# One transfer in place of two for rows of maxima and stores of parts, and a new placing of all steps

**Trace summary.** The page is one execution under the profiler, slowest core; times in us unless marked ns, Lnnn a source line. Parts: engine busy times, 40 slices in busy tenths (PEclk is TensorE's granted clock), DMA queues, the critical chain, the costliest instruction groups (busy, mean ns, idle before and its releaser), DMA issues.

```text
span 1014.7 us, 13732 instructions
## 1 busy us (share of the span) xinstructions
PE 945.7 (93%) x4113; PEld 354.6 (35%) x4113; DVE 605.8 (60%) x2060; ACT 581.5 (57%) x1140; POOL 475.6 (47%) x873
## 2 busy tenths in 40 slices
PE   6987887778999999999999999999999999999996
PEld 2221231222334333333334333343233334544443
DVE  3586988995667557667577557756766634433100
ACT  4665866565656565656666575656565555444332
POOL 5144756555545355536455555536444544232210
PEclk8987999889999999999999999999999999999999
DMA  2312310112111210301131110310000110110200
GB/s 61 108 54 74 110 46 25 46 35 67 33 53 37 78 44 3 93 33 52 32 78 39 53 43 20 84 45 30 23 22 2 42 53 11 42 53 1 73 21 10
DMA packets 42305, 46.45 MB, mean 46 GB/s; under 512 B 7804, under 2 KB 31599, under 8 KB 40879
## 3 DMA queue, kind: packets, MB, share of 16 engines
q1 hardware_dynamic: 42230, 45.57, 15.9%
HBM read 37.40 MB, written 7.73 MB: 44 GB/s over the span
## 4 chain that ended last, share of the span: by engine, by line
PE 80%; DVE 10%; issue 3%; POOL 2%; DMA 2%; SPq 1%; ACT 1%; POOLq 0%; DVEq 0%; ACTq 0%
PE ps L870 77%; DVE biased L1201 5%; PE ps L881 2%; DMA q_stack<-max_parts 1%; DMA x_row<-shares 1%; PE ps L1000 1%; SPq L564 1%; DVE den L1299 0%; DVE den L1301 0%; SPq L572 0%; DVE x_res L1168 0%; PE ps L978 0%; POOL probs L687 0%; PE ps L1035 0%; ACT normed_a L797 0%
## 5 line engine op out<-in xcount | busy, mean ns | idle before, releaser
L1201 DVE CUSTOM_DVE_ANT_0 biased<-ps,band 128x512 bf16<-128x512 f32 x512 | 329.4, 684 | 190.9 <-PE ps L870 190.3
L687 POOL TENSOR_TENSOR probs<-probs,near 128x128 f32<-128x128 f32 x512 | 241.2, 479 | 277.9 <-ACT probs L784 271.0
L784 ACT ACTIVATE probs<-ps 128x512 f32<-128x512 f32 x512 | 276.2, 600 | 33.3 <-PE ps L870 32.5
L840 ACT ACTIVATE hidden<-ps 128x512 f32<-128x512 f32 x256 | 152.7, 596 | 241.0 <-PE ps L870 240.1
L870 PE MATMUL ps<-hidden,w 128*128 128x512 f32 x512 | 276.6, 622 | 0.0
L870 PE MATMUL ps<-x_share,w 128*128 128x512 f32 x512 | 264.1, 598 | 6.7 <-issue 4.7
L870 PE MATMUL ps<-k_stack,q_stack 60*128 60x512 bf16 x512 | 164.2, 395 | 20.7 <-DVE maxima L1201 20.3
L870 PE MATMUL ps<-q_stack,k_stack 62*128 62x512 bf16 x512 | 161.7, 393 | 8.1 <-DMA q_stack<-max_parts 7.2
L870 PE MATMUL ps<-probs,v_aug 128*18 128x512 f32 x1024 | 139.1, 616 | 0.8 <-POOL probs L687 0.8
L870 PEld LDWEIGHTS ps<-x_share,w 128*128 128x128 f32 x512 | 94.2, 191 | 110.5 <-issue 100.4
L698 POOL TENSOR_TENSOR x_share<-x_row,h_t_d 128x512 f32<-128x512 f32 x64 | 81.8, 1278 | 100.6 <-DMA x_row<-shares 56.1
(11 more groups left out here) (234 smaller groups left out, 920.6 us busy)
## 6 DMA issues: line engine op xcount, KB each, us to landing
x_row<-shares SPq DMA_DIRECT2D x64, 256.0 KB, 3.8
qk_parts_dram<-qk_parts SPq DMA_DIRECT2D x84, 64.0 KB
q_stack<-qk_parts_dram SPq DMA_DIRECT2D x42, 128.0 KB
k_stack<-qk_parts_dram SPq DMA_DIRECT2D x42, 128.0 KB
w<-in_w SPq DMA_DIRECT2D x16, 256.0 KB, 3.8
x_in<-in_x SPq DMA_DIRECT2D x8, 256.0 KB, 2.8
q_stack<-max_parts SPq DMA_DIRECT2D x128, 2.0 KB
x_attn<-in_x SPq DMA_DIRECT2D x8, 256.0 KB, 4.6
```

The costliest lines, as they stand in the source:

```text
L687: pool.tensor_tensor(block_, block_, near[:, head(g, r), :], ALU.mult).then_inc(S["near_done"], 1)
L784: act.activation(probs[:, step % 2, r, :], ps[:, bank_of_exp(UNITS * b + v), :], ACT.Exp, scale=SLOPES[head(step // NT, r)]).then_inc(S["e ...
L840: act.activation(hidden[:, n % 2, :], ps[:, bank_of_block(k), :], ACT.Relu).then_inc(S["hidden_s"], 1)
L1201: dve.tensor_tensor_reduce(biased[:, u % 4, :], ps[:, bank_of_max(UNITS * b + u), :], band[:, (NT - 1 - i) * P:(NT - 1 - i) * P + SEQ], 1. ...
```

**Timings so far.**

| | before |
|---|---|
| time, median of 3 | 1017.87 us |
| the profiled execution's own time / its span | 1016.51 / 1014.7 us |
| TensorE matmuls busy | 945.7 us (93%) |
| VectorE busy | 605.8 us (60%) |
| ScalarE busy | 581.5 us (57%) |
| GpSimd busy | 475.6 us (47%) |
| issues of rows of maxima / stores of parts / stack loads | 128 / 84 / 84 |

**Computes.**

```python
x = x + _layernorm(_L0_attn_ref(_layernorm(x), ...))   # attention with a bias by distance
x = x + _layernorm(_L0_ffn_ref(_layernorm(x), ...))    # base product and 8 gated LoRA experts
x = x + _layernorm(_L1_attn_ref(_layernorm(x), ...))   # WKV scan along the sequence
x = x + _layernorm(_L1_ffn_ref(_layernorm(x), ...))    # 8 experts, the best 2 kept
...
q, k, v = jnp.split(qkv, 3, axis=-1)
scores = jnp.einsum('bhid,bhjd->bhij', q, k) / scale
scores = scores + _alibi_bias(N_HEADS, seq_len, M_SLOPE, x.dtype)[None]
attn = jax.nn.softmax(scores, axis=-1)
out = jnp.einsum('bhij,bhjd->bhid', attn, v)
```

**Change tried.** A row of maxima goes out for both halves of the heads in one transfer, so that a group has two transfers in place of four; the semaphore counts follow. A store of parts covers all 128 partitions, and the layout in memory has the heads of both halves next to each other for each feature. The places of nearly all steps are others: of the tables, those that concern the first batches are shown.

```diff
     2: [
-        (-30.25, "load_x"), (-22, "stats_a"), (-20.8, "norm_a"), (-18.3, "ht_a"), (-14.75, "q_mm"), (-12.42, "k_mm"),
-        (-10.66, "split_rest"), (-9.5, "split_mid"), (-8.86, "split_low"), (-8.72, "store_parts"), (-6.24, "v_mm"),
-        (20, "load_skip")],
+        (-28.3, "load_x"), (-24.2, "stats_a"), (-21.85, "norm_a"), (-19.2, "ht_a"), (-14.55, "q_mm"),
+        (-12.37, "k_mm"), (-10.72, "split_rest"), (-9.62, "split_mid"), (-9.16, "split_low"), (-7.63, "store_parts"),
+        (-5.31, "v_mm"), (20, "load_skip")],
     3: [
-        (-39, "load_x"), (-29.29, "stats_a"), (-24.76, "norm_a"), (-20.81, "ht_a"), (-16.92, "q_mm"),
+        (-37.9, "load_x"), (-29.19, "stats_a"), (-26.41, "norm_a"), (-20.06, "ht_a"), (-17.47, "q_mm"),
...
 STACKS_OF = {
     1: [
-        -10.1, -9.67, -9.41, -9.2, -6.89, -6.37, -5.4, -4.82, -4.37, -3.92, -3.75, -2],
+        -9.95, -7.37, -7.3, -7.12, -6.88, -5.99, -4.88, -3.12, -2.79, -2.3, -2.21, -1.38],
...
-            in_rows = [t["parts"][i].rearrange("k p n -> (k p n)").rearrange("(two k d h n) -> two k d h n", two=2, k=3, d=DH, n=SEQ)
+            in_rows = [t["parts"][i].rearrange("k p n -> (k p n)").rearrange("(k d two h n) -> two k d h n", two=2, k=3, d=DH, n=SEQ)
                        for i in range(2)]
+
+            in_heads = [t["parts"][i].rearrange("k p n -> (k p n)").rearrange("(k d h n) -> k h d n", k=3, d=DH, n=SEQ)
+                        for i in range(2)]
...
                         sp.wait_ge(S[made], at(b, i + 1, 2))
-                        for half in range(2):
-                            sp.dma_start(in_rows[i][half, PLACES[i][part]].rearrange("d h n -> h d n"),
-                                         qk_parts[i][HALF * half:HALF * half + HALF, part, :]
-                                         ).then_inc(S["low_stored" if part == 2 else "parts_stored"], 16)
+                        sp.dma_start(in_heads[i][PLACES[i][part]],
+                                     qk_parts[i][:, part, :]).then_inc(S["low_stored" if part == 2 else "parts_stored"], 16)
...
             def max_rows(b, g):
                 sp.wait_ge(S["misc_free"], use("max_t", b, g) + 1)
-                for par in range(2):
-                    for k in range(2):
-                        row = HALF * par + MAX_ROW + k
-                        sp.dma_start(q_stack[row:row + 1, b % 2, 2 * g:2 * g + 2, :].rearrange("k h (i c) -> k (h i) c", c=P),
-                                     max_parts[2 * NT * par:2 * NT * par + 2 * NT, k, :]).then_inc(S["mrow"], 16)
+                for k in range(2):
+
+                    rows = q_stack[MAX_ROW + k:HALF + MAX_ROW + k + 1:HALF, b % 2, 2 * g:2 * g + 2, :]
+                    sp.dma_start(rows.rearrange("two h (i c) -> two (h i) c", c=P), max_parts[:, k, :]
+                                 ).then_inc(S["mrow"], 16)
```

More of the change, by code:

```diff
@@ L65 @@
 PREPARE = [
-    (-19.8, "load_x"), (-18.52, "stats_a"), (-16.04, "norm_a"), (-14.94, "ht_a"), (-14.17, "q_mm"), (-13.51, "k_mm"),
-    (-12.94, "split_rest"), (-11.5, "split_mid"), (-11.46, "split_low"), (-10.7, "store_parts"), (-9.43, "v_mm"),
+    (-21.15, "load_x"), (-19.1, "stats_a"), (-18.1, "norm_a"), (-14.19, "ht_a"), (-13.52, "q_mm"), (-12.4, "k_mm"),
+    (-12.13, "split_rest"), (-10.77, "split_mid"), (-10.57, "split_low"), (-10.48, "store_parts"), (-9.18, "v_mm"),
     (20, "load_skip")]
@@ L73 @@
     1: [
-        (-43.55, "load_x"), (-19.6, "stats_a"), (-15.6, "norm_a"), (-14.44, "ht_a"), (-14, "q_mm"), (-12.82, "k_mm"),
-        (-12.34, "split_rest"), (-11.24, "split_mid"), (-11.14, "split_low"), (-10.42, "store_parts"), (-9.6, "v_mm"),
-        (20, "load_skip")],
-    2: [
-        (-30.25, "load_x"), (-22, "stats_a"), (-20.8, "norm_a"), (-18.3, "ht_a"), (-14.75, "q_mm"), (-12.42, "k_mm"),
-        (-10.66, "split_rest"), (-9.5, "split_mid"), (-8.86, "split_low"), (-8.72, "store_parts"), (-6.24, "v_mm"),
-        (20, "load_skip")],
@@ L81 @@
-    3: [
-        (-39, "load_x"), (-29.29, "stats_a"), (-24.76, "norm_a"), (-20.81, "ht_a"), (-16.92, "q_mm"),
-        (-16.88, "k_mm"), (-13.49, "split_rest"), (-12.81, "split_mid"), (-11.96, "split_low"),
-        (-11.63, "store_parts"), (-2.11, "v_mm"), (20, "load_skip")],
-    4: [
-        (-21.15, "load_x"), (-17.95, "stats_a"), (-17.55, "norm_a"), (-15.05, "ht_a"), (-14.43, "q_mm"),
-        (-13.24, "k_mm"), (-12.37, "split_rest"), (-9.76, "split_mid"), (-9.53, "split_low"), (-8.31, "store_parts"),
-        (-7.13, "v_mm"), (20, "load_skip")]}
+        (-43.5, "load_x"), (-22.3, "stats_a"), (-17.25, "norm_a"), (-14.54, "ht_a"), (-13.79, "q_mm"),
@@ new lines @@
+        (-12.31, "k_mm"), (-12.24, "split_rest"), (-11.68, "split_mid"), (-10.88, "split_low"),
+        (-10.03, "store_parts"), (-8.26, "v_mm"), (20, "load_skip")],
+    2: [
+        (-28.3, "load_x"), (-24.2, "stats_a"), (-21.85, "norm_a"), (-19.2, "ht_a"), (-14.55, "q_mm"),
+        (-12.37, "k_mm"), (-10.72, "split_rest"), (-9.62, "split_mid"), (-9.16, "split_low"), (-7.63, "store_parts"),
+        (-5.31, "v_mm"), (20, "load_skip")],
+    3: [
+        (-37.9, "load_x"), (-29.19, "stats_a"), (-26.41, "norm_a"), (-20.06, "ht_a"), (-17.47, "q_mm"),
+        (-16.63, "k_mm"), (-15.27, "split_rest"), (-13.34, "split_mid"), (-13.05, "split_low"),
+        (-11.68, "store_parts"), (-2.58, "v_mm"), (20, "load_skip")],
@@ L89 @@
+    4: [
+        (-18.75, "load_x"), (-16.42, "stats_a"), (-14.45, "norm_a"), (-13.18, "ht_a"), (-12.81, "q_mm"),
+        (-12.01, "k_mm"), (-11.83, "split_rest"), (-10.71, "split_mid"), (-10.59, "split_low"),
+        (-10.07, "store_parts"), (-6.8, "v_mm"), (20, "load_skip")]}
 CHAIN = [
-    (23.95, "heads_all"), (24.65, "attn_mm"), (25, "res_a"), (25.7, "stats_b"), (25.8, "norm_b"), (26.65, "lora_t"),
-    (26.9, "route"), (27, "outer"), (27.8, "outer_t"), (29, "lora_mm"), (29.39, "stats_bo"), (29.85, "res_b"),
@@ L92 @@
[L92 to L95, removed]
+    (23.85, "heads_all"), (24.7, "attn_mm"), (25.15, "res_a"), (25.5, "stats_b"), (25.9, "norm_b"), (26.6, "lora_t"),
@@ new lines @@
+    (26.9, "route"), (27.2, "outer"), (27.8, "outer_t"), (28.95, "lora_mm"), (29.59, "stats_bo"), (29.8, "res_b"),
+    (30.51, "stats_c"), (31.52, "norm_c"), (33.14, "wkv_t"), (33.14, "delta"), (33.57, "mix_k"), (34.93, "wkv_k"),
+    (35, "mix_v"), (35.22, "wkv_v"), (35.62, "mix_r"), (35.82, "wkv_r"), (36.06, "wkv_num"), (36.34, "wkv_gate"),
+    (37.12, "wkv_mul"), (37.57, "wkv_out"), (38.15, "stats_co"), (38.89, "res_c"), (39.43, "stats_d"),
+    (40.17, "norm_d"), (40.95, "moe_t"), (42.38, "gate"), (42.5, "share"), (43.6, "share_t")]
@@ L96 @@
 CHAIN_OF = {
     0: [
[L98 to L102, removed]
@@ L103 @@
-        (39.74, "stats_d"), (40.02, "norm_d"), (41.27, "moe_t"), (42.17, "gate"), (42.54, "share"),
-        (42.77, "share_t")],
-    1: [
[L106 to L112, removed]
@@ L113 @@
-    7: [
[L114 to L120, removed]
+        (23.9, "heads_all"), (25.3, "attn_mm"), (26.3, "res_a"), (27.25, "stats_b"), (28.3, "norm_b"),
@@ new lines @@
+        (28.9, "lora_t"), (29.25, "route"), (29.7, "outer"), (30.11, "outer_t"), (30.26, "lora_mm"),
+        (30.65, "stats_bo"), (30.9, "res_b"), (31.09, "stats_c"), (32.15, "norm_c"), (32.4, "wkv_t"),
+        (32.66, "delta"), (33.18, "mix_k"), (33.31, "wkv_k"), (33.36, "mix_v"), (34.65, "wkv_v"), (34.67, "mix_r"),
+        (35.01, "wkv_r"), (35.2, "wkv_num"), (35.96, "wkv_gate"), (36.41, "wkv_mul"), (37.4, "wkv_out"),
+        (38.08, "stats_co"), (39.5, "res_c"), (39.82, "stats_d"), (40.2, "norm_d"), (41.62, "moe_t"), (41.74, "gate"),
@@ new lines @@
+        (42.58, "share"), (43.16, "share_t")],
+    1: [
+        (23.85, "heads_all"), (23.94, "attn_mm"), (24.37, "res_a"), (24.89, "stats_b"), (25.73, "norm_b"),
+        (26.6, "lora_t"), (26.83, "route"), (27.11, "outer"), (27.69, "outer_t"), (29.08, "lora_mm"),
+        (29.38, "stats_bo"), (29.94, "res_b"), (30.89, "stats_c"), (31.25, "norm_c"), (32.63, "wkv_t"),
+        (32.95, "delta"), (33.23, "mix_k"), (33.95, "wkv_k"), (33.97, "mix_v"), (34.24, "wkv_v"), (34.97, "mix_r"),
+        (35.37, "wkv_r"), (35.57, "wkv_num"), (35.61, "wkv_gate"), (38.16, "wkv_mul"), (38.92, "wkv_out"),
+        (39.11, "stats_co"), (39.57, "res_c"), (40.16, "stats_d"), (40.59, "norm_d"), (41.76, "moe_t"),
+        (43.24, "gate"), (43.69, "share"), (44.75, "share_t")],
@@ new lines @@
+    7: [
+        (23.85, "heads_all"), (24.05, "attn_mm"), (25.3, "res_a"), (25.85, "stats_b"), (26.35, "norm_b"),
+        (26.9, "lora_t"), (27.4, "route"), (27.7, "outer"), (28.45, "outer_t"), (28.9, "lora_mm"),
+        (30.15, "stats_bo"), (30.9, "res_b"), (31.35, "stats_c"), (31.82, "norm_c"), (32.33, "wkv_t"),
+        (33.24, "delta"), (33.75, "mix_k"), (33.9, "wkv_k"), (34.16, "mix_v"), (35.38, "wkv_v"), (35.8, "mix_r"),
+        (36.69, "wkv_r"), (37.71, "wkv_num"), (37.8, "wkv_gate"), (38.67, "wkv_mul"), (38.77, "wkv_out"),
```

(40 more changed lines are left out.)

**Effect.** The kernel now needs 1.3% less time.

| | before | after |
|---|---|---|
| time, median of 4 (range) | 1017.33 us (1014.98 to 1018.51) | 1002.80 us (1002.58 to 1007.47) |
| ratio after to before, 95% interval | | 0.9867 (0.9849 to 0.9885) |
| the profiled execution's own time / its span | 1016.51 / 1014.7 us | 1002.81 / 1001.0 us |
| mean granted clock of TensorE in that execution | 0.975 | 0.987 |
| issues of rows of maxima / stores of parts | 128 / 84 | 64 / 42 |

The kernel became 14.5 us faster. The busy time of stretches of the kernel after comes first; its columns are those of the earlier trace rows.

What follows compares the result with a forecast made beforehand. The prediction took TensorE as the bound from 240 us, with slack before. From 1017.87 us it took 6 us for the stall and 2 us for the new placing, giving about 1010 us, range 1002 to 1017.

Steps and rivals of the forecast that it cites:

- TensorE is the bound from 240 us on, so the gain lies before: From 240 us TensorE is busy 128.92 of 130 us, so SyncE's issues cannot matter; slack lies before, 45.70 of 65 us busy.
- The stall of 6.96 us near 84 us comes from the x load that holds SyncE, and 6 us of it are gained: Group 2's rows go out behind a held x load and seven stack loads; TensorE idles until 90.91 us; 6 us removed.
- Two issues in place of four shorten that stall by about 1.35 us: At group 2's rows of maxima, issued from 80.78 us in 2.70 us, halving the issues saves about 1.35 us.
- In the other groups, earlier rows bring nothing, since the waits for rows come to 7.2 us, 7.0 of them this one: Outside the one stall, earlier rows of maxima gain nothing, as that stall is 7.0 of 7.2 us of waits.
- The stores save six issues a batch, off the path: In each batch the stores of parts need six fewer issues, off the path, so no time was counted for them.
- The new places bring about 2 us more between 110 and 240 us: From 110 to 240 us the new placing gains about 2 us, an estimate, as VectorE's busy time there is unchanged.
- The rival, that the stack loads put off would come too late: Later stack loads land after batch 1's first maxima, one of two ways to end slower, about 1023 us; slower had chance 0.14.

**Why the prediction came out as it did.**

The main cause of the measured outcome is SyncE's queue, at two places. About half of the gain is what the rows of maxima hold up behind them in it: with two issues in place of four for each group and nothing else changed, the kernel took 1009.51 us beside 1016.12 us (ratio 0.9935, 0.9919 to 0.9951), and with two idle transfers put back behind each pair 1015.69 us beside 1016.92 us. Whether it is the time of issuing or the traffic of the transfers that holds up the rest was not separated. About half is one load, that of batch 3's x, which waited in the queue for batch 2's normalization with stack loads behind it: moved by one number, alone, it gave 1010.85 us beside 1017.00 us (0.9949, 0.9929 to 0.9968). The new transfers and that one number together gave 0.9869 (0.9848 to 0.9889), and the whole change 0.9867 (0.9849 to 0.9885).

The direction and the range held: 1010 us was forecast, 1002 to 1017, and 1002.80 us was measured, at the very edge of the range. The gain was put at 7.9 us and was 14.5 us. Step by step:

- **TensorE is the bound from 240 us on, so the gain lies before.** Nearly right. The lead over the kernel before, read from the start of VectorE's copies of the maxima, is 18.4 us at the start of batch 3 and 13.2 us at the last copy of batch 7. That nothing from SyncE matters later was too strong: in batch 3 TensorE waits 1.98 us for the experts' shares in the kernel before, and 0.59 us with the rows halved alone.
- **The stall of 6.96 us near 84 us comes from the x load that holds SyncE, and 6 us of it are gained.** Right in mechanism; that the size fits is partly luck. In the changed kernel the lead grows by 6.0 us from group 1 to group 3 of batch 0, and moving that load alone gained 6.2 us (3.3 to 7.2 us by the interval). But with the load moved alone only 3.1 us are won between these groups, since a wait of 3.02 us for group 1's rows is left, and in the changed kernel the 6.0 us are what is left after a new wait of 3.92 us, told under the rival below.
- **Two issues in place of four shorten that stall by about 1.35 us.** Wrong. With the new transfers and the old places the stall stayed at 7.12 us: the stack loads stood ahead of the rows, and when the rows were issued mattered little. The packets of the trace show it: the rows' 32 packets of 256 bytes all go between 87.73 and 88.11 us, and from 81 us until then two packets of the stack loads are in flight at nearly any moment. The Trainium skill says in "DMA: Bandwidth & Descriptors", section "Two DMAs through the same engine are not ordered", that within one queue of one engine descriptors start in order. The trace fits it: those rows were all issued by 79.54 us, behind seven stack loads, and released TensorE at 88.81 us.
- **In the other groups, earlier rows bring nothing, since the waits for rows come to 7.2 us, 7.0 of them this one.** This is the step that failed, and it made the sum too small by about 6.6 us. The row was read rightly, and TensorE hardly waits for rows elsewhere. But a shorter stay in a queue serves what stands behind it. The two idle transfers behind each pair of rows show this: they left the rows issued as early, and took back all but 1.2 us. The waits for the experts' shares, which do stand behind the rows, fell by 1.0 and 1.4 us with the rows halved. The Trainium skill, in "DMA: Bandwidth & Descriptors", section "Issuing engines are not separate DMA queues", calls the time to initiate a transfer usually small relative to the transfer itself. The trace agrees transfer by transfer: the issue of a row of shares takes 0.43 us, and it lands 3.8 us later (medians in the kernel before). But here one engine issues everything in order, so the issues add up for what stands behind: a pair of spare issues near 226 us is 1.36 us, and 32 such pairs undid nearly all of the 6.6 us.
- **The stores save six issues a batch, off the path.** Borne out: all new transfers took 1009.79 us and the rows alone 1009.51 us, each beside its own runs of the kernel before, with ratios 0.9928 and 0.9935. Beside the moved x load the new transfers do more: with that load alone moved, 3.02 us of waiting for group 1's rows were left, and none together with the new transfers, where the first four stack loads go out 4.9 us earlier. From group 1 to group 3 of batch 0 the lead then grows by 9.0 us in place of 3.1 us. How much of this is the stores was not tested by itself, and by the medians of the runs the two parts no more than add up.
- **The new places bring about 2 us more between 110 and 240 us.** The size was wrong on both sides. In the execution with the new places alone they win 9.75 us from batch 1 to batch 3, and the later batches then take 113.44 us in place of 112.08 us each and give back 4.6 us; a wait of 5.63 us at 96 us, for late stack loads, is new as well. In net nothing shows beside the x load.
- **The rival, that the stack loads put off would come too late.** It did happen, on a smaller scale than was feared. Batch 1's first product waits for all its stack loads; TensorE stood 3.92 us ahead of it in the changed kernel, and 5.63 us with only the places changed. The last packet of these loads ends at 89.75 and 95.53 us, and the product starts 0.60 us later in both. The stall that went was longer, so the change still wins there; but the new transfers with only the x load moved have no such wait, and win 9.0 us where the whole change wins 6.0. Something of the kind came also when the old places of the later steps were put back into the changed kernel: a store of results held SyncE, one stack load came late, and TensorE stood for 6.45 us.

What stays open: 2.4 us of the 6.6 us of the halved rows are seen as shorter waits. The rest goes with a higher granted clock, 0.95 in place of 0.91 from 110 to 250 us, and goes again when the idle transfers come in (0.91). Over all executions the mean clock is 0.9824 with the rows halved and 0.9781 before; over 1009 us and 1016 us that is at most about 4.5 us of TensorE's time, an estimate. With the x load moved alone the clock is no higher than before (means of 0.9755 and 0.9763), so that half of the gain is another one. Whether the shorter waits are what keeps the clock up was not separated.

**What to carry to other kernels.**

Where one engine issues all transfers in order, price an issue by what stands behind it, not only by who waits for its data: list, behind each group of small transfers, the next load that an engine on the critical path waits for. Before placing dozens of steps anew, look for an issue that waits for a semaphore with urgent loads behind it; here one number was worth as much as all the new places. And test a list of places only as a whole: half of an old one and half of a new one made a stall that neither has.

**What the runs showed of the hardware that was not expected.**

The same code may run at either level of TensorE's clock from one execution to the next. From group 0 to group 1 of batch 0 the kernel before and the one with the later x load have the same instructions; their stretches read:

```profile
50.55:66.56 16.01, 13.68 (x57) 4.04 (x61) 12.80 (x47) 8.41 (x18) 5.98 (x11) 0.79 0.28 72
```

```profile
50.34:64.13 13.79, 11.03 (x57) 3.62 (x61) 12.75 (x45) 8.38 (x18) 5.99 (x11) 1.00 0.29 78
```

The 57 matmuls take 13.68 us at a mean clock of 0.79 and 11.03 us at 1.00, and the stretch is 2.22 us longer. So one profile beside another can err by 2 us in such a stretch, and a small gain has to be read from the runs.

While TensorE stood still near 84 us in the kernel before, the transfers were far from saturated:

```profile
84.00:91.00 7.00, 0.09 (x2) 0.09 (x3) 0.68 (x4) 0.00 (x0) 0.31 (x1) 0.70 0.13 53
```

The DMA share of 0.13 is that of about two of the 16 engines (2/16 = 0.125), and the packets of the trace show two in flight at nearly any moment of these 7 us. They are those of the stack loads: the eight loads from 76.73 us on have 128 packets of 8 KB. The four rows of maxima have 32 packets of 256 bytes; 24 of them are through by 84.20 us, and the last 8 go from 89.49 to 89.75 us, between packets of the stack loads. With the rows sent in two transfers, all 32 packets go that late, from 86.92 to 87.29 us in the kernel with that one change, and the wait is nearly as long (6.71 us). So 53 GB/s in all, and still 7 us of waiting: the rows were held by the loads ahead of them, not by the amount that moved. Why the stack loads keep to two at a time was not tested. The granted clock fell as well, to a mean of 0.70 of full speed. The Trainium skill describes this in "TensorE: Matmul & The Clock Gate", section "HAM oscillation — how this bites in real kernels": a wait for a transfer lets the clock drop, and the next work starts slow. The trace agrees: after the stall TensorE's next matmuls of 512 columns, which took 0.39 us at 83.56 us, took 0.63 us at 91.31 us.
